# Placing second choices from the top of an expert's slots down, and making the one-hot tiles on VectorE alone

**Trace summary.** One profiled execution on the slowest core, in us unless ns is written; L12 is line 12 of the kernel. 1 busy time (PEld: TensorE's weight loads), 2 busy tenths in 40 slices (PEclk: granted clock), 3 DMA queues, 4 the chain that ended last, 5 costly groups with the idle time before them and its releaser, 6 DMA issues.

```text
span 1155.8 us, 22617 instructions
## 1 busy us (share of the span) xinstructions
PE 1027.0 (89%) x7922; PEld 991.0 (86%) x7922; DVE 793.4 (69%) x2382; ACT 418.0 (36%) x844; POOL 693.1 (60%) x728
## 2 busy tenths in 40 slices
PE   4754999999899999859999999449999999999996
PEld 3653999999899999849899999339999999999996
DVE  4987777777577776625566665577676776777764
ACT  3532322222222232147777776323222232222221
POOL 3435667667666677515454454457676776676764
PEclk9955999999999999969999999659999999999998
DMA  9522343332333322160111111123333324422320
GB/s 327 176 63 84 61 127 95 118 124 73 118 89 113 128 79 79 57 200 20 37 38 37 38 37 41 52 91 56 125 99 118 95 77 132 140 78 87 89 63 9
DMA packets 68543, 106.10 MB, mean 92 GB/s; under 512 B 20836, under 2 KB 51560, under 8 KB 68400
## 3 DMA queue, kind: packets, MB, share of 16 engines
q0 software_dynamic: 23680, 56.62, 16.5%
q1 hardware_dynamic: 44784, 48.44, 13.3%
HBM read 81.98 MB, written 37.95 MB: 104 GB/s over the span
## 4 chain that ended last, share of the span: by engine, by line
PE 65%; issue 8%; POOL 5%; DMA 5%; DVE 5%; ACT 1%; POOLq 0%; DVEq 0%; SPq 0%
PE bank L585 31%; PE bank L598 16%; PE bank L668 7%; PE bank L679 6%; PE bank L567 2%; DMA io<-token_sums,cur_out 2%; DMA token_sums<-io,cur_out 1%; POOL token_sums L395 1%; POOL io L386 1%; POOL rows L370 1%; PE bank L530 1%; POOL oh_code L340 1%; DVE io L1077 1%; DMA normed_tokens<-half_gate 1%; POOL w_hl L348 1%
## 5 line engine op out<-in xcount | busy, mean ns | idle before, releaser
L585 PE MATMUL bank<-xT,w_hl 128*128 128x256 f32 x3840 | 523.9, 286 | 4.9 <-DVE xT L1029 2.8
L585 PEld LDWEIGHTS bank<-xT,w_hl 128*128 128x128 f32 x3840 | 487.4, 193 | 5.9 <-DVE xT L1029 3.6
L787 ACT ACTIVATE act<-bank 128x256 f32<-128x256 f32 x320 | 122.9, 384 | 542.8 <-PE bank L585 541.3
L598 PE MATMUL bank<-w_hl,m_ring 128*128 128x256 f32 x1920 | 284.0, 284 | 11.4 <-DVE m_ring L1062 10.7
L598 PEld LDWEIGHTS bank<-w_hl,m_ring 128*128 128x128 f32 x1920 | 252.9, 192 | 14.7 <-DVE m_ring L1062 13.3
L1058 DVE TENSOR_TENSOR act<-act,bank 128x256 f32<-128x256 f32 x320 | 133.6, 418 | 126.4 <-ACT act L787 126.2
L370 POOL DMA_INDIRECT rows<-normed_tokens,cur_in x160 | 160.7, 1005 | 71.4 <-issue 33.3
L1062 DVE TENSOR_TENSOR m_ring<-act,m_ring 128x256 fp32r<-128x256 f32 x320 | 137.5, 430 | 10.9
L497 POOL TENSOR_TENSOR sqsum<-sqsum,sq 128x512 f32<-128x512 f32 x56 | 72.6, 1296 | 92.0 <-ACT sq L857 91.8
L386 POOL DMA_INDIRECT io<-token_sums,cur_out x80 | 84.3, 1054 | 49.0 <-DMA token_sums<-io,cur_out 26.2
L386 POOL DMA_INDIRECT io<-out_x,cur_out x80 | 84.3, 1054 | 46.9 <-DMA out_x<-io,cur_out 23.8
(11 more groups left out here) (131 smaller groups left out, 1029.7 us busy)
## 6 DMA issues: line engine op xcount, KB each, us to landing
w_raw<-in_L_ffn_W_in SPq DMA_DIRECT2D x16, 1024.0 KB, 5.4
normed_tokens<-xn SPq DMA_DIRECT2D x16, 516.0 KB, 4.0
w_raw<-in_L_ffn_W_out SPq DMA_DIRECT2D x16, 512.0 KB, 7.0
x<-in_L_attn_inputs SPq DMA_DIRECT2D x8, 512.0 KB, 7.8
x<-token_sums SPq DMA_DIRECT2D x8, 512.0 KB, 7.5
out_x<-x SPq DMA_DIRECT2D x8, 512.0 KB, 2.9
rows<-normed_tokens,cur_in POOLq DMA_INDIRECT x160, 3.7
io<-token_sums,cur_out POOLq DMA_INDIRECT x80
```

The lines of the kernel that those rows point to most:

```text
L585: mm = nc.tensor.matmul(bank[s % 4][:, half * SW:(half + 1) * SW], w_in_hl[:, (q // CPE) % 2, a, kt, f0:f0 + P], xT[:, q % 2, c, kt, 0:SW] ...
L598: mm = nc.tensor.matmul(bank[4 + q % 2][:, sl * D:(sl + 1) * D], m_ring[:, s % 4, a, sl * P:(sl + 1) * P], w_out_hl[:, q // CPE, c, ft, :] ...
L787: nc.scalar.activation(m_act[:, s % 4, :], bank[s % 4][:, 0:SW], ACT.Gelu).then_inc(gelu_done, 1)
```

**Old kernel.**

| what | value |
|---|---|
| median of 3 runs | 1157.88 us (1157.46 to 1163.14) |
| the profiled execution: time | 1157.6 us |
| its span | 1155.8 us |
| TensorE matmul busy | 1027.0 us (89%) |
| VectorE busy | 793.4 us (69%) |
| GpSimd busy | 693.1 us (60%) |
| ScalarE busy | 418.0 us (36%) |

**Task.**

```python
C = ceil(K * S / E * 1.25)                 # K=2 choices, S=4096 tokens, E=8 experts: C=1280 slots
probs = softmax(xf @ Wg);  top_vals, top_idx = top_k(probs, K)
flat_idx = top_idx.T.reshape(-1)           # all first choices, then all second choices
onehot = one_hot(flat_idx, E);  cum = cumsum(onehot, axis=0) - 1
loc = cum taken at flat_idx                # rank of a choice within its expert
keep = loc < C;  gates = top_vals * keep / sum of the kept ones
buf[e, loc] = x of the token               # where kept
out_e = (gelu(buf @ W_in a-half) * (buf @ W_in g-half)) @ W_out
y = sum over k of out_e[e, loc] * gate
x = x + 0.5 * moe(layernorm(x));  x = x + attention(layernorm(x));  x = x + 0.5 * moe(layernorm(x))
```

**Change tried.** Second choices of an expert are ranked from slot 1279 down (the rank is taken among second choices alone), so no totals are needed for the slot. Each chunk's first and second choices are marked together. The one-hot of the low part is made twice, times tile number and times partition number, by VectorE alone, tile by tile: 12 instructions per choice and chunk. TensorE takes 16 matmuls of 80 columns per chunk in the place of 4 of 160 columns for each choice's chunk. The totals are still used for `loc`, which sets `keep`; that computation now comes after the row numbers. The gates are stored in token order, so that the load of gates reads with `cur_in` and `rows_gate` goes.

```diff
-            def mark(g, k, r):
-                nc.vector.tensor_tensor(oh_hi[:, g % MARKS, :, :], per_slot(iota_hi[:], ST_ALL), per_tile(place_hi[:, tiles], ST_ALL), ALU.is_equal)
-                ins = nc.vector.tensor_tensor(oh_lo[:, g % MARKS, :, :], per_slot(iota_lo[:], P), per_tile(place_lo[:, tiles], P), ALU.is_equal)
-                ins.then_inc(marks_ready, 1)
+            def mark(r):
+                for k in range(K):
+                    g = K * r + k
+                    if g >= MARKS:
+                        dve.wait_ge(marks_done, g - MARKS + 1)
+                    for t in range(CT):
+                        lo, hi = place_lo[:, k, t:t + 1], place_hi[:, k, t:t + 1]
+                        nc.vector.tensor_scalar(mark_hi(g, t), iota_hi[:, k, :], hi, None, ALU.is_equal)
+                        nc.vector.tensor_scalar(mark_lo_tile(g, t), iota_lo[:, k, :], lo, float(P * (CT * (r % CH) + t + 1)),
+                                                ALU.is_equal, ALU.mult)
+                        ins = nc.vector.tensor_scalar(mark_lo_partition(g, t), iota_lo[:, k, :], lo, pcol[:, 0:1],
+                                                      ALU.is_equal, ALU.mult)
+                    ins.then_inc(marks_ready, 1)
...
-            def marks(g, dst, first=True, last=True):
-                pe.wait_ge(tile_coded, g + 1)
-                pe.wait_ge(partition_coded, g + 1)
-                for t in range(CT):
-                    mm = nc.tensor.matmul(dst[:, 160:160 + 2 * ST_ALL], oh_lo[:, g % MARKS, t, :], oh_code[:, g % MARKS, :, t, :],
+            def marks(r, dst):
+                for k in range(K):
+                    g = K * r + k
+                    pe.wait_ge(marks_ready, g + 1)
+                    for t in range(CT):
+                        for n, lo in enumerate((mark_lo_tile, mark_lo_partition)):
+                            mm = nc.tensor.matmul(dst[:, 160 + k * ST_ALL:160 + (k + 1) * ST_ALL], lo(g, t), mark_hi(g, t),
...
-            def second_marks(layer, dst):
-                for r in range(CH):
-                    marks(marks_count(layer, 1) + r, dst, r == 0, r == CH - 1)
...
-            for r in range(CH):
-                code_tiles(marks_count(0, 1) + r, 1, r)
...
-            for r in range(CH):
-                code_partitions(marks_count(0, 1) + r)
...
-                sp.dma_start(gates_d[layer].rearrange("(p t) k -> p (t k)", p=P),
-                             half_gate[:].rearrange("p t k -> p (t k)")).then_inc(gates_stored, 16)
+                sp.dma_start(gates_d[layer].rearrange("(t p) k -> p t k", p=P), half_gate[:]).then_inc(gates_stored, 16)
...
-                slot_places(1, slice(0, T))
-                for r in range(CH):
-                    mark(marks_count(layer, 1) + r, 1, r)
```

More of the change, by code:

```diff
@@ L52 @@
 MARKS = 3
+MARK_COLS = 2 * P + ST_ALL
 EPS = 1e-5
@@ L69, in macaron_kernel @@
     xnorm_v = xnorm.rearrange("(c t p) d -> c p t d", t=CT, p=P)
-    gates_d = [nc.dram_tensor(f"token_gates{n}", (P * T, K), F32, kind="Internal").ap() for n in range(2)]
+    gates_d = [nc.dram_tensor(f"token_gates{n}", (TOKENS, K), F32, kind="Internal").ap() for n in range(2)]
     gates_v = xnorm[:, D:DR].rearrange("(t p) k -> p t k", p=P)
@@ L96, in macaron_kernel @@
         rows = sb("rows", [P, IN_BUFS * SL, DR])
-        oh_lo = sb("oh_lo", [P, MARKS, CT, P], BF16)
-        oh_hi = sb("oh_hi", [P, MARKS, CT, ST_ALL], BF16)
-        oh_code = sb("oh_code", [P, MARKS, 2, CT, ST_ALL], BF16)
+        marks_b = sb("marks_b", [P, MARKS, CT, MARK_COLS], BF16)
         pcol = sb("pcol", [P, 1])
[L101 to L104, removed]
+        iota_lo = sb("iota_lo", [P, K, P], BF16)
+        iota_hi = sb("iota_hi", [P, K, ST_ALL], BF16)
+        table = sb("table", [P, K, ST_ALL])
         rows_in = sb("rows_in", [P, ST_ALL], I32)
         rows_out = sb("rows_out", [P, ST_ALL], I32)
-        rows_gate = sb("rows_gate", [P, ST_E], I32)
         choice_mask = sb("choice_mask", [P, ST_ALL, K])
@@ L137, in macaron_kernel @@
         loc = sb("loc", [P, K, T])
-        place_lo = sb("place_lo", [P, T])
-        place_hi = sb("place_hi", [P, T])
-        full = sb("full", [P, T])
+        place_lo = sb("place_lo", [P, K, CT])
+        place_hi = sb("place_hi", [P, K, CT])
+        full = sb("full", [P, K, CT])
         half_gate = sb("half_gate", [P, T, K])
@@ L152, in macaron_kernel @@
         code = sq[:, 1, 0:ST_ALL]
-        row_f = sq[:, 1, ST_ALL:3 * ST_ALL].rearrange("p (a n) -> p a n", a=2)
+        row_f = sq[:, 1, ST_ALL:2 * ST_ALL]
         gate_t = sq[:, 1, 3 * ST_ALL:3 * ST_ALL + 3 * T].rearrange("p (a t) -> p a t", a=3)
@@ L179, in macaron_kernel @@
         marks_ready, marks_done, table_added = sem("marks_ready"), sem("marks_done"), sem("table_added")
-        tile_coded, partition_coded = sem("tile_coded"), sem("partition_coded")
         totals_done, rows_ready, exp_in, exp_done = sem("totals_done"), sem("rows_ready"), sem("exp_in"), sem("exp_done")
@@ L209, in xn_slot, with mark_lo_tile, mark_lo_partition, mark_hi @@
             return r % XN if r < CH else 2 + r % 2
-        def marks_count(layer, k):
-            return (K * layer + k) * CH
+        def mark_lo_tile(g, t):
+            return marks_b[:, g % MARKS, t, 0:P]
+        def mark_lo_partition(g, t):
+            return marks_b[:, g % MARKS, t, P:2 * P]
+        def mark_hi(g, t):
+            return marks_b[:, g % MARKS, t, 2 * P:2 * P + ST_ALL]
         block = ctx.enter_context(nc.Block())
@@ L297, in _ @@
             nc.gpsimd.iota(iota_e[:], pattern=[[1, E]], base=0, channel_multiplier=0, allow_small_or_imprecise_dtypes=True)
-            nc.gpsimd.iota(tile_code[:], pattern=[[1, K * T]], base=1, channel_multiplier=0, allow_small_or_imprecise_dtypes=True)
             nc.gpsimd.iota(pcol[:], pattern=[[0, 1]], base=0, channel_multiplier=1, allow_small_or_imprecise_dtypes=True)
-            nc.gpsimd.iota(iota_lo[:], pattern=[[1, P]], base=0, channel_multiplier=0, allow_small_or_imprecise_dtypes=True)
-            nc.gpsimd.iota(iota_hi[:], pattern=[[P, ST_ALL]], base=0, channel_multiplier=0, allow_small_or_imprecise_dtypes=True)
+            nc.gpsimd.iota(iota_lo[:, 0, :], pattern=[[1, P]], base=0, channel_multiplier=0, allow_small_or_imprecise_dtypes=True)
+            nc.gpsimd.iota(iota_lo[:, 1, :], pattern=[[-1, P]], base=P - 1, channel_multiplier=0, allow_small_or_imprecise_dtypes=True)
+            nc.gpsimd.iota(iota_hi[:, 0, :], pattern=[[1, ST_ALL]], base=0, channel_multiplier=0, allow_small_or_imprecise_dtypes=True)
+            nc.gpsimd.iota(iota_hi[:, 1, :], pattern=[[ST_E, E], [-1, ST_E]], base=ST_E - 1, channel_multiplier=0,
+                           allow_small_or_imprecise_dtypes=True)
             nc.gpsimd.memset(before[:], 1.0)
@@ L332, in power_norm @@
                 power(3, c, msq_ready, norm_ready)
[L334 to L341, removed]
             def split(b, n, m):
@@ L379, in load_gates @@
                             out=slot_in[q][:, s, D:DR], out_offset=None, in_=gates_d[layer],
-                            in_offset=bass.IndirectOffsetOnAxis(ap=rows_gate[:, n:n + 1], axis=0)).then_inc(gate_loaded[q], 16)
+                            in_offset=bass.IndirectOffsetOnAxis(ap=cur_in[:, 0, n:n + 1], axis=0)).then_inc(gate_loaded[q], 16)
                 def load_sums(i, q):
@@ L433, in pair @@
                         store_sums(i, q)
-                pool.wait_ge(rows_ready, 4 * layer + 1)
+                pool.wait_ge(rows_ready, 3 * layer + 1)
                 for b in range(XN):
@@ L443, in experts @@
                     load_slots(q)
-                pool.wait_ge(rows_ready, 4 * (layer + 1))
+                pool.wait_ge(rows_ready, 3 * (layer + 1))
                 copy_mask(0, 0)
@@ L470, in _ @@
                     power_b(c + 3)
-                code_tiles(c, 0, c)
                 if c < 4:
@@ L490, in _ @@
                     n = c * ST + st
-                    if st == 0 and c >= 3:
-                        code_tiles(marks_count(1, 0) + c - 3, 0, c - 3)
                     if st >= 1 and n < ATT_STEPS:
@@ L507, in _ @@
                         power_a(c + 2)
-            for r in range(CH):
-                code_tiles(marks_count(1, 1) + r, 1, r)
             experts(1)
@@ L540, in place @@
                                  stop=True).then_inc(place_done, 1)
-            def marks(g, dst, first=True, last=True):
-                pe.wait_ge(tile_coded, g + 1)
-                pe.wait_ge(partition_coded, g + 1)
-                for t in range(CT):
-                    mm = nc.tensor.matmul(dst[:, 160:160 + 2 * ST_ALL], oh_lo[:, g % MARKS, t, :], oh_code[:, g % MARKS, :, t, :],
-                                          start=(first and t == 0), stop=(last and t == CT - 1))
-                mm.then_inc(marks_done, 1)
+            def marks(r, dst):
[5 more added lines that the diff above has]
```

(80 more changed lines are left out.)

**Predicted.** It put the serial stretch from each layer's last slot numbers to the last table addition on the path. Saving 28 us, less 8 (layer 1 routing), 6 (attention) and 6 (gates), gave -8: 1150 us, range 1137 to 1163.

**Effect.** Run time went up by 3.7%.

The kernel became slower: 1201.85 us (median of 4 runs, 1198.97 to 1205.57) against 1157.67 us (median of 4 runs), a ratio of 1.0366 with a 95% interval of 1.0339 to 1.0393. The forecast was 1150 us, in a range of 1137 to 1163.

What follows compares the result with a forecast made beforehand.

Steps and rivals of the forecast that it cites:

- three prices: Time given back: +8 us in layer 1's routing, +6 in the attention, +4 and +2 for the gates in layers 1 and 2.
- The second marks leave the path: Between last logits and last table addition, 17.9 us shrinks to some 4, saving about 14 us per layer, 28 in all.
- VectorE's marks in layer 1: Layer 1's routing: 24 small tiles a chunk replace two large ones, 1.5 us more; five or six chunks pay, +8 us.
- the late chunks: Layer 1's routing: late chunks have 2 us of VectorE idle in 10 and hide the added marking.
- The attention: TensorE busy 99.12 of 100 us; twelve more small matmuls a chunk at about 0.1 us, five chunks, +6 us.
- The gate store: Scattered 8-byte pieces take 7.8 us for 1.4, delaying weights, second write and GpSimd's loop: +4 us layer 1, +2 layer 2.
- The arithmetic now ahead of the gates: The loc arithmetic, now before the gates are stored, takes 2 us; counted within the gates' +4 and +2 us.
- The thought that layer 2 suffers less: Gate delay costs +2 us in layer 2, its waits running through TensorE, against +4 in layer 1 through GpSimd and transfers.
- The strongest way to a slower kernel: Gates cost 4 us per layer, marks nearer 0.2 us each: 22 + 6 + 8 = 36 us back against 28, about 1166 us.

**Why the prediction was wrong.**

The kernel was forecast to gain 8 us and lost 44 (48 in the traced executions). The gain itself was sized well; every one of its three prices was too low, one of them was of another kind than forecast, and a fourth was missing. The marks in layer 1 were 17 us over their price, the attention 14 and its tail 8, and the gates 16. In the traces: -27.6 us saved, +25.1 for layer 1's routing, +20.3 in the attention, +7.6 in its tail, +22.4 behind the gate store, together +47.8.

- **The second marks leave the path: right.** 28 us were expected from both layers. From the last logits to the row numbers the traces show 24.95 us become 10.45 in layer 1 and 23.48 become 10.40 in layer 2, 27.6 us in all.
- **VectorE's marks in layer 1: mis-sized, 25.1 us for 8.** The prediction took 24 instructions at 0.11 us from neighbouring small instructions (on 128x80 fp32 elements), 2.6 us, 1.5 more than the old pair, and let the late chunks hide it, so +8 us. The instructions start 0.15 to 0.23 us apart and take 4.3 us, 3.2 more than the old pair's 1.1. VectorE is busy 96% of the stretch, and the seven periods grew by 3.6 us in the mean, 25.1 us in all: 22.4 for the marks and 5 for more waiting beside GpSimd's instructions, less 2 of idle time used up. That alone outweighs the 14.5 us saved in the layer. The late chunks hid little: the idle time of 2 us, read off a 10 us window before, was 1.6 and 0.8 us in the last two periods, and together these two still grew by 5.5 us. The Trainium skill, "VectorE: DVE Perf Modes", section "The TRN2 errata — SBUF-src ops pay a fixed extra latency per instruction", speaks of a fixed cost for each instruction; the trace agrees in so far as 80 columns take 0.15 us from start to start and 128 columns 0.16.
- **The attention: the wrong mechanism, 20.3 us for 6.** It was +6 us, for more matmuls on a full TensorE, at about 0.1 us each. The twelve matmuls cost 0.5 us a chunk, some 0.04 each. What costs is that TensorE, in program order, waits 2.46 us for the second choices' tiles, 3.0 us a chunk period together (27.8 to 30.8). By the stores of attended tokens the growth is 20.3 us up to the last of them (from the reload of x, 237.6 before and 257.9 after): 12.5 us of such waits, some 3 of added matmuls, and some 5 of matmuls at a lower granted clock (0.95 in one period and 0.81 in the last). The step that failed is a term put at nothing: VectorE's longer marks had no price in the attention. VectorE was busy only 67 us in 100 there before, but TensorE stands waiting for the last of them.
- **The tail of the attention: not foreseen.** Between the last of those stores and the last logits 14.3 us became 21.9. Five VectorE instructions that met GpSimd's weight splitting took 5.1 us longer (4.6 for the copy, two one-hots and scan, 0.5 for a later one), and the wait for marks takes the 2.5 others. Before, VectorE was idle for 4.85 us of that splitting. GpSimd then had marks to code first; with that work gone it splits weights earlier, while VectorE makes one-hots.
- **The gate store: right in kind, 22.4 us for 6.** It was priced as the similar scattered write, 7.8 us, with a delay of 4 and 2 us for the layers. It takes 18.7 and 15.0 us, and what it delays is not the gates alone: slot loads, weights and the second gate write run beside it or behind it. The layers' experts take 9.5 and 12.9 us more; 4.7 of the latter are TensorE's matmuls at a lower granted clock. The arithmetic now ahead of the gates, priced at 2 us, is not it: from the row numbers to the store's issue 6.8 us became 8.0 in layer 1, and 5.1 became 5.6 in layer 2. The thought that layer 2 suffers less because its chain ran through TensorE failed: the chain of waits after runs through the slot loads (16.77 us) and the second gate write (8.17 us).
- **The strongest way to a slower kernel**, 1166 us, named the marks and the gates. Its 22 us for the marks of layer 1 came near the 25.1 measured. Its 8 us for the gates was a third of the 22.4, and it kept 6 us for the attention, where 27.9 came with the tail.

The main cause of the measured outcome is the lengthened marking on VectorE, 4.3 us a chunk for 1.1: it costs 22.4 of the 25.1 us in layer 1, where VectorE sets the pace, and through TensorE's waits 15 of the 27.9 us up to the last logits of layer 2, against 27.6 us saved. The scattered gate store is the second, up to 22.4 us. More waiting of VectorE beside GpSimd (5 us in layer 1, 5.1 in the tail) and TensorE at a lower granted clock (some 5 us in the attention, 4.7 in layer 2's experts) come with them. That the shares belong to these parts of the change is argued from the two traces; no kernel with one part undone was measured. Open also is why the store takes 18.7 us when the second gate write, the same 32 KB in the same 8-byte pieces, takes 10.6 in the same layer: the slot loads and weights that run at the same time are a candidate, and only a run without them would tell.

**What to carry to other kernels.**

Work taken off a serial stretch and spread over a stream is free only where the stream's pace-maker has room: compare the added time of a chunk with the idle time of one chunk period, and then ask which engine, in its program order, will stand waiting for the last of the added instructions. Price many small instructions by the distance of their starts for the same operation and operand kinds, and not by the shortest neighbours. When work is taken off an engine, look at what it starts earlier instead: GpSimd, freed of coding marks, split weights just when VectorE needed its short instructions. When a store is re-laid so that a later load is simpler, count its contiguous bytes: 32 KB in 8-byte pieces took 15.0 and 18.7 us here for 1.4, and while it ran the next load's issue took 12.4 us for 0.5.

**What the runs showed of the hardware.**

- VectorE's comparison of a 128x80 bf16 tile started 0.15 us before the next instruction, that of a 128x128 tile 0.16 us; the form with the second scalar read from a tensor (`pcol`) 0.22 to 0.23 us. Cut into tiles of 128 columns the work of the low part costs as much as in one instruction over 512 (0.61 us from the old instruction's start at 753.37 to the next at 753.98, 0.15 a tile), so the difference comes mostly from the number of tiles made, three for two and two choices for one; the high part went from 0.10 to 0.15 us a tile.
- A VectorE instruction on 128x16 elements took 1.68 us beside GpSimd's weight splitting, and 0.19 us without it.
- A 32 KB store took 1.4 us with 256 contiguous bytes a partition, and 18.7 and 15.0 us in 8-byte pieces. SyncE's issue of the weight load right behind the 1.4 us store took 0.47 us, and 12.44 us behind the 18.7 us store.
- The same 203 attention-period matmuls took 28.08 us at a granted clock of 1.00 and 29.63 us at a mean of 0.95.
